# Unused matrix products in the waits of the last output chain of a fused adaLN block

## What was changed

In the output chain of the last pair alone, TensorE gets products of a 128x128 block of `w_hi` with 512 columns of `w_hi`, written to `sT[:, 0, :]`, which nobody reads afterwards. They stand in its order just ahead of each stage's wait: 10 ahead of the first four transposes of the attention output, 4 ahead of each half of the output projection, 30 ahead of the transposes of h2, 3 ahead of each of the two gate products, 10 ahead of the first transposes of the hidden activations, 4 ahead of each half of the down product. Together they are 72.

```diff
+            def turn_over(p, n):
+
+                if p.index() == PAIRS - 1:
+                    pe.wait_ge(exp_ok, 20 * PAIRS)
+                    for _ in range(n):
+                        mm(sT[:, 0, :], w_hi[:, 0, 0, 0:P], w_hi[:, 0, 0, 0:512], start=True, stop=True)
+
             def behind(p, s, now):
                 for i in due(now, "trans_o", s):
+                    turn_over(p, 10 if i == 0 else 0)
                     yield from trans_o(p, i)
                 for i in due(now, "proj_o", s):
+                    turn_over(p, 4)
                     yield from project_o(p, i)
                 for i in due(now, "trans_h2", s):
+                    turn_over(p, 30)
                     yield from trans_h2(p)
                 for i in due(now, "gate", s):
+                    turn_over(p, 3)
                     yield from gate_up(p, i, 0)
                 for i in due(now, "up", s):
                     yield from gate_up(p, i, 1)
                 for i in due(now, "trans_hq", s):
+                    turn_over(p, 10 if i == 0 else 0)
                     yield from trans_hq(p, i)
                 for i in due(now, "down", s):
+                    turn_over(p, 4)
                     yield from down(p, i)
```

## The computation

```
h = layernorm(x) * (1 + ca) + sa
x = x + ga * attn(h)                 # q, k, v, causal softmax, out @ proj_w.T + proj_b
h = layernorm(x) * (1 + cb) + sb
gate = fp4_linear(h, w_gate);  y = fp4_linear(h, w_up)     # (704, 256)
x = x + gb * fp4_linear(silu(gate) * y, w_down)
```

## The kernel as it stood

| | |
|---|---|
| time, median of 3 runs | 1742.31 us (1739.48 to 1743.16) |
| the profiled execution's own time | 1739.74 us |
| its span | 1737.7 us |
| mean granted TensorE clock | 0.979 |
| TensorE busy | 1675.4 us (96%) |
| VectorE busy | 1378.7 us (79%) |
| ScalarE busy | 722.0 us (42%) |

### One profiled run, no edit

One profiled execution on the slowest core, in us unless ns is written; L12 is line 12 of the kernel. 1 busy time (PEld: TensorE's weight loads), 2 busy tenths in 40 slices (PEclk: granted clock), 3 DMA queues, 4 the chain that ended last, 5 costly groups with the idle time before them and its releaser, 6 DMA issues.

```text
span 1737.7 us, 31869 instructions
## 1 busy us (share of the span) xinstructions
PE 1675.4 (96%) x11394; PEld 1526.5 (88%) x11394; DVE 1378.7 (79%) x3377; ACT 722.0 (42%) x1430; POOL 237.8 (14%) x528
## 2 busy tenths in 40 slices
PE   6789999999999999999999999999999999999984
PEld 3579999999999999999999999999999999999983
DVE  6868778788877878888787888878788887878864
ACT  3324444444444444444444444444444444444420
POOL 1221111111111011111101111111111111111100
PEclk9789999999999999999999999999999999999996
DMA  7232232232233233223223322322332232233210
GB/s 177 66 97 54 73 77 58 75 83 74 60 79 89 53 80 83 68 56 89 73 57 92 83 65 58 83 70 66 80 83 58 77 83 66 64 80 80 56 38 20
DMA packets 188301, 126.80 MB, mean 73 GB/s; under 512 B 153064, under 2 KB 167400, under 8 KB 186096
## 3 DMA queue, kind: packets, MB, share of 16 engines
q1 hardware_dynamic: 188144, 124.78, 28.4%
HBM read 53.15 MB, written 37.77 MB: 52 GB/s over the span
## 4 chain that ended last, share of the span: by engine, by line
PE 94%; DVE 4%; issue 2%; ACT 1%; DMA 0%; POOL 0%; POOLq 0%; SPq 0%; DVEq 0%; ACTq 0%
PE po L1390 25%; PE mx L1345 9%; PE sT L1370 9%; PE sT L1368 9%; PE pF L1288 7%; PE pF L1290 6%; PE pF L1292 6%; PE pS L1288 5%; PE pS L1292 5%; PE pS L1290 5%; PE pS L1322 3%; PE pF L1410 2%; PE pF L1464 1%; PE mx L1352 1%; DVE mx L1071 1%
## 5 line engine op out<-in xcount | busy, mean ns | idle before, releaser
L1390 PEld LDWEIGHTS po<-area 128*128 128x128 f32 x4608 | 680.6, 192 | 26.5 <-DMA area<-v_scr 1.7
L1390 PE MATMUL po<-area 128*128 128x65 f32 x4608 | 667.5, 259 | 1.7 <-DVE o_pos L1081 1.0
L1071 DVE CUSTOM_DVE_ANT_0 mx<-mx,mask_b 128x128 f32<-128x128 f32 (+7 forms) x512 | 390.0, 767 | 120.3 <-PE mx L1345 111.2
L846 ACT ACTIVATE area<-sT 128x512 f32<-128x512 f32 (+1 forms) x640 | 346.4, 556 | 309.7 <-PE sT L1370 306.3
L1368 PE MATMUL sT<-q_st,k_st 128*128 128x512 f32 (+3 forms) x768 | 292.0, 380 | 3.9 <-issue 2.3
L1370 PE MATMUL sT<-q_mx,k_one 65*128 65x512 f32 (+3 forms) x768 | 285.0, 383 | 0.0
L1345 PE MATMUL mx<-k_st,q_st 128*128 128x512 f32 (+4 forms) x768 | 267.1, 386 | 9.4 <-DVE m_col L1071 9.1
L739 POOL TENSOR_SCALAR_AFFINE_SELECT area<-area 128x128 f32<-128x128 f32 (+1 forms) x384 | 139.4, 367 | 762.2 <-ACT area L846 761.6
L831 ACT COPY tok<-pS 128x512 f32<-128x512 f32 x188 | 111.0, 591 | 245.8 <-PE pS L1292 245.8
L1288 PE MATMUL pS<-w_hi,h_hi 128*128 128x512 f32 x376 | 156.1, 415 | 5.8 <-DVE w_lo L1024 2.9
L1368 PEld LDWEIGHTS sT<-q_st,k_st 128*128 128x128 f32 x768 | 146.9, 191 | 16.4 <-issue 2.5
(11 more groups left out here) (170 smaller groups left out, 2697.9 us busy)
## 6 DMA issues: line engine op xcount, KB each, us to landing
k_st<-k_st SPq DMA_DIRECT2D x32, 512.0 KB, 4.1
q_mx<-q_st SPq DMA_DIRECT2D x64, 256.0 KB, 3.3
v_scr<-tok SPq DMA_DIRECT2D x64, 256.0 KB, 2.0
area<-v_scr SPq DMA_DIRECT2D x64, 256.0 KB, 3.6
o_scr<-o_pos SPq DMA_DIRECT2D x128, 128.0 KB, 2.4
area<-o_scr SPq DMA_DIRECT2D x32, 512.0 KB, 3.2
xs<-in_L_attn_x_dram SPq DMA_DIRECT2D x32, 128.0 KB, 2.1
xr<-in_L_attn_x_dram SPq DMA_DIRECT2D x32, 128.0 KB, 2.1
```

The source lines that it names most:

```text
L846: a.activation(probs[:, k % SLOTS, 0:UCOLS[u]], sT[:, k % 2, 0:UCOLS[u]], ACT.Exp, scale=SCALE).then_inc(exp_ok, 1)
L1071: v.tensor_tensor_reduce(src, src, mask_b[:, (NT - 1 - t) * P:], 1.0, -3e38, ALU.add, ALU.max, accum_out=m_col[:, g, t:t + 1]).then_inc(mx ...
L1390: last = mm(po[:, t % 4, :], probs[:, k % SLOTS, o + P * i:o + P * (i + 1)], v_pos[:, p.par, g, kt, :], start=(u in (0, 3) and i == 0), st ...
```

## Expected

The prediction took TensorE's work, much at half clock, to be on the path in the last 44 us, where one output chain runs alone. Stage gains of 5.3 us, less about 0.6 us, gave 1737.6 us, range 1734.2 to 1741.2.

## Measured

New time over old: 0.9966, so close to no change.

The changed kernel took 1735.91 us (median of 20 runs, 1731.19 to 1739.92), the kernel before 1741.62 us in the same series (20 runs, 1738.0 to 1745.67). The ratio is 0.9966 with a 95% interval of 0.9958 to 0.9975: 5.7 us by the medians, 4.4 to 7.3 us by the interval (1741.62 times 0.0025 and 0.0042). The profiled execution took 1735.93 us; its span was 1734.1 us and its mean granted clock 0.987 (0.979 before).

A forecast was written before the change was run, and what follows sets the result against it.

The forecast's parts named there:

- the last two terms: End of the last output chain: last transposes to lose 0.4 us, last nine down products 1.0 us, at full clock.
- First transposes: Start of the last chain, transposes of the attention output: 0.5 us shorter if the clock stays at 1.00.
- Projection and second transposes: Output projection and the transposes with it in the last chain: 1.4 us shorter if the clock stays at 1.00.
- Transposes of h2: Transposes behind the 8.1 us wait for VectorE's rounding: 0.3 us shorter if the clock stays at 1.00.
- First gate and up products: Behind the transposes of h2: 12 products at 0.33 instead of about 0.17 us, 1.7 us shorter.
- Last transposes: Transposes ahead of the last down half: 0.4 us shorter if the clock stays at 1.00.
- Last nine down products: End of the last chain: 1.0 us shorter if the clock stays at 1.00.
- The first down half gains nothing: First half of the down product: no gain, as VectorE's rounding ends beside it.
- The deduction of 0.6 us: Taken off the 5.3 us: over a microsecond stays idle before each down half, so the clock may fall for the last stage.
- Nothing real is held back: In the waits: 30 unused products fill 7.0 of 8.1 us, 10 fill 2.3 of 2.4 us, so real products start undelayed.
- The other side: Clock falls nevertheless, unused products run at half speed and outlast the waits; kernel near 1751 us; chance of slower 0.04.

## Review

### Why the prediction was right

**Main cause.** The gain comes from TensorE's granted clock in the last output chain. Before, TensorE stood still for up to 8.1 us between stages, and the clock was at 0.50 (1.2 GHz) for about 26 of the chain's 41 us in its first trace (read in windows of 0.5 us); most of the real products behind the waits, which are on the path, ran at half speed. With 512-column products in the waits the clock stayed at 1.00 (2.4 GHz) up to the last transposes, and the chain went from 40.95 and 42.27 us in two traces to 36.86 and 36.93 us. With all 72 unused products cut to 16 columns, so that the array stood still again, the kernel took 1741.56 us against 1740.06 us for the kernel before on the same chip (ratio 1.001, 0.9997 to 1.0023), and the chain 41.56 and 41.48 us in two traces. The Trainium skill, "TensorE: Matmul & The Clock Gate", part 1, "What's actually happening", says that "the default state is throttled, and activity releases the throttle"; the trace agrees, with 0.50 in the gate and up products behind the empty wait and 1.00 behind the filled one.

**The size.** A gain of 4.7 us was forecast (1737.6 us from 1742.31 us) and 5.7 us measured, between 4.4 and 7.3 us. The reasoning found the mechanism, but not each term, and that the total came out so near is in part luck: the last two terms fell 1.0 us short, against 0.6 us taken off for it, while one execution of the kernel before lost 1.2 us more in a stage that was not in the sum. By the stage borders of the traces the chain gave back 4.1 us and, with the second trace of the kernel before, 5.4 us, 4.7 us by the means; whether the rest up to 5.7 us is scatter or still longer chains stays open. The timed runs show the gain as a whole; the terms below rest on one or two traces each. Without the 30 products of the longest wait the chain was 1.8 us longer in its trace, but the median of the runs (1734.90 us) was that of the full change (1734.92 us) on the same chip.

- *First transposes, 0.5 us.* 1.15 us became 0.69 us, which is 0.46 us. But in a second trace of the kernel before they already took 0.70 us, so this term is not there in every execution.
- *Projection and second transposes, 1.4 us.* 3.52 us became 2.18 us, 1.34 us. The second trace before had 3.82 us here, and 2.97 us instead of 1.73 us in the second half of the projection. A gain in that half was not in the sum at all, since the one trace at hand showed it at full clock. It made the gain of that execution 5.4 us (42.27 less 36.9) where the first gave 4.1 us.
- *Transposes of h2, 0.3 us.* 0.72 us became 0.47 us.
- *First gate and up products, 1.7 us.* 4.17 us became 2.49 us, 1.68 us: the largest term. The forecast's own figures, 12 products at 0.33 instead of 0.17 us, give 1.9 us; from start to start the products took 0.32 us before and 0.175 us after, which is the 1.7 us. With only the 30 products of the 8.1 us wait taken out, it was 4.23 us again.
- *Last transposes, 0.4 us.* This missed: 0.93 us became 0.91 us. The clock had just fallen, behind idle gaps of 1.0, 1.4 and 0.9 us in a row; with these gaps filled it stayed up, in one trace.
- *Last nine down products, 1.0 us.* Mis-sized: they went from 2.62 to 1.93 us, 0.69 us, but started 0.27 us late, as the four unused products ahead of them ran at half speed, for 2.06 us, past VectorE's last step. The net is 0.42 us.
- *The first down half gains nothing.* True: from ScalarE's cast ahead of it to the last transposes it was 4.49 us before and 4.53 us after.
- *The deduction of 0.6 us for a clock that falls at the end.* It stood for both misses, by the same mechanism, but was too small: against the 1.4 us forecast for the last two terms about 0.4 us came, 1.0 us less. With 13, 9 and 3 unused products in the last gaps in place of 10, 4 and 0, the clock stayed at 1.00, the transposes took 0.58 us and the products 1.56 us, and the chain was 1.1 us shorter.
- *Nothing real is held back* by the unused products. True but for those 0.27 us. The first transposes, behind the first ten unused products, came 3.06 us after the start of the last down products of the second-to-last pair, and 3.04 us after it in the kernel before. The three products ahead of the second gate product cost nothing: VectorE reached its work on it 5.10 us after its second step in both kernels.

**The other side.** The fear was that the clock would fall in spite of the work, so that 30 products would outlast the 8.1 us wait. It did not: they took 6.99 us at 1.00. It happened in small with the last four, 0.27 us. (The two groups named in that working, 12.9 us in an 8.1 us wait and 4.3 us in 2.4 us, add 6.7 us to 1742.3 us, which is 1749.0 us and not 1751 us.)

### What to carry to other kernels

In a chain in which TensorE waits for other engines between short bursts, read the granted clock over the bursts, not over the whole span: here it was 0.98 over the kernel and 0.50 in about 26 of the last chain's 41 us. Unused wide products in the waits gave the time back here, where they were fewer than the wait holds at full clock. Where a group of smaller gaps was left behind them, the clock fell, and four unused products ran slowly and held back real work by 0.27 us. A gain of this kind is best sized from several traces of the kernel before, since one trace may show a stage at full clock that another shows at half; and a step of 1 us, visible in one stage of one trace, drowns in a total that scatters by several microseconds from run to run.

### What was unexpected of the hardware

- The clock fell in the changed kernel at about 1726.8 us (0.85 from 1726.6 to 1726.8 us, 0.50 from there) although TensorE had not stood still longer than 1.4 us at a time in the last 20 us (the gaps ahead were 1.0, 1.4 and 0.9 us with work between them). With those gaps cut to about 0.3 us and less, it did not fall, in one trace. In the kernel before it fell at about 1694.85 us, only 1.2 us after the end of TensorE's last product before the load wait; that product's burst of 1.5 us had a gap of 1.16 us ahead of it. So in these traces short gaps close together came before a fall as the long wait did. The Trainium skill, "TensorE: Matmul & The Clock Gate", in "HAM oscillation — how this bites in real kernels", tells of a wait that lets the clock fall so that the next tile starts slowly; the trace of the kernel before agrees at the 8.1 us wait, behind which the transposes and products ran at 0.50.
- The kernel before, executed twice, had its clock at 0.50 in different stages: the second half of the projection was at 1.00 once and at 0.50 once, 1.73 and 2.97 us. Whether the execution or the chip made this difference is not shown.
- Three wide products right ahead of the gate and up products did not bring the clock back once it had fallen in a wait; from the first of them to the real product behind them it was 1.42 us (1712.67 less 1711.25 us), and the real product came 0.08 us later than without work ahead of it.
